# Mixture-of-experts feed-forward, one core: routed steps re-ordered, and a third of one transposition carried over DRAM

## The diff under test

A step of TensorE becomes: gate of block i, turn of g of block i-1, up of block i, the third piece of down of block i-3, the first two pieces of down of block i-2. For the first 67 blocks TensorE turns only two pieces of g. The third piece (128 rows x 96 columns) is transposed by VectorE inside squares of 32x32 and put together over DRAM: SyncE stores it, loads it back with the squares in their new places, ScalarE casts it to the high part and GpSimd subtracts for the low part. The results of down go round four banks instead of two. Gathers run nine blocks ahead instead of five, and in the order of ScalarE and VectorE the turned g comes later in the step. At the start, each group of x is issued one turn of SyncE's loop sooner, and the first two experts later.

```diff
+            def store_squares(b):
+                sp.wait_ge(s_sq, b + 1)
+                sp.dma_start(g_dram[b].rearrange("(p f) -> p f", p=P), sq[b % 2][:, 0:REST]).then_inc(s_sqst, 16)
+            def load_squares(b):
+                sp.wait_ge(s_sqst, 16 * (b + 1))
+                sp.wait_ge(s_D, UE + max(b - 1, 0))
+                sp.dma_start(gw[b % 2][0:REST, :].rearrange("p (q r) -> p q r", q=4),
+                             g_dram[b].rearrange("(q p r) -> p q r", q=4, r=32)).then_inc(s_gw[b % 2], 16)
...
+            load_x(3)
             for i in range(NG):
-                if i + 3 < NG:
-                    load_x(i + 3)
+                if i + 4 < NG:
+                    load_x(i + 4)
...
-                if i in (2, 5):
-                    load_expert((i - 2) // 3)
+                if i in (5, 6):
+                    load_expert(i - 5)
...
-            for i in range(4, NBLK):
-                turn_rows(i)
+            for i in range(5, NBLK + 2):
+                if i < NBLK:
+                    turn_rows(i)
+                if i - 5 < NSQ:
+                    load_squares(i - 5)
+                if i - 4 < NSQ:
+                    store_squares(i - 4)
...
+            def rest_low(b):
+                pool.wait_ge(s_gwh, b + 1)
+                pool.tensor_tensor(gt_l[b % 2][0:REST, REST_COLS], gw[b % 2][0:REST, :],
+                                   gt_h[b % 2][0:REST, REST_COLS].bitcast(F32), ALU.subtract).then_inc(s_gwl, 1)
...
             for i in range(NBLK):
-                if i + 5 < NBLK:
-                    pool.wait_ge(s_act, UE + i + 2)
-                    gather(i + 5)
+                if i + 1 < NSQ:
+                    rest_low(i + 1)
+                if i + AHEAD < NBLK:
+                    pool.wait_ge(s_act, UE + i + AHEAD - 4)
+                    gather(i + AHEAD)
...
-                for c in range(FC):
+                for c in range(FULL if squared(i) else FC):
                     n = P if c < FULL else REST
                     mm = pe.transpose(TB[0:n, c * P:(c + 1) * P], g[:, c * P:c * P + n], ident[:])
...
-            def e_step(i, par, e_prev, e, following):
-                e_turn_g(i - 1)
-                e_next = e_gate_up(i, par, e, following)
-                e_down(i - 1, 1 - par, e_prev)
-                return e_next
+            def e_step(i, at, es, following):
+                e_gate(i, at % 2, es[-1])
+                e_next = es[-1] if following is None else expert_of(following)
+                e_turn_g(i - 1)
+                e_up(at % 2, es[-1])
+                if not known(i, LAG_SQ) and squared(i - LAG_SQ):
+                    e_down_rest(i - LAG_SQ, at - LAG_SQ, es[-1 - LAG_SQ])
+                if not known(i, LAG):
+                    e_down(i - LAG, at - LAG, es[-1 - LAG])
+                return es[1:] + [e_next]
...
+            def rest_high(b):
+                sc.wait_ge(s_gw[b % 2], 16 * (b // 2 + 1))
+                sc.copy(gt_h[b % 2][0:REST, REST_COLS], gw[b % 2][0:REST, :]).then_inc(s_gwh, 1)
...
-                e_high(i - 1)
                 if i + 1 < NBLK:
                     r_high(i + 1)
+                if 0 <= i - LAG_SQ < NSQ:
+                    rest_high(i - LAG_SQ)
...
                 e_silu(i)
+                e_high(i - 1)
...
+            def squares_of_g(i):
+                v.wait_ge(s_g, UE + i + 1)
+                if i >= 2:
+                    v.wait_ge(s_sqst, 16 * (i - 1))
+                v.transpose(sq[i % 2][:, 0:REST].rearrange("p (q r) -> p q r", r=32),
+                            g[:, MAIN_F:F].rearrange("p (j q) -> p q j", j=32)).then_inc(s_sq, 1)
```

More of the change, by code:

```diff
@@ L57, in adaln_moe @@
     TURN = 12
+    HEAD = 5
+    LAG = 2
+    AHEAD = LAG + 7
+    DIRECT = 4
+    NSQ = NBLK - DIRECT
+    MAIN_F = FULL * P
+    LAG_SQ = LAG + 1
+    NYE = 4
     WARM = 7
@@ L79, in adaln_moe @@
     y_dram = nc.dram_tensor("y_rows", (TOPK * T + NBLKP * P, D), F32, kind="Internal").ap()
+    g_dram = nc.dram_tensor("g_squares", (NSQ, P * REST), F32, kind="Internal").ap()
     with ExitStack() as ctx:
@@ L120, in adaln_moe @@
             x1_half = [sb(f"x1_half{i}", [P, TG, 2 * D], U16, proj) for i in range(2)]
+        with ExitStack() as own:
+            sq, gw = [], []
+            for i in range(2):
+                sb(f"pad_sq{i}", [P, MAIN_F], F32, own)
+                sq.append(sb(f"sq{i}", [P, P], F32, own))
+                sb(f"pad_gh{i}", [P, GT - MAIN_F - P], F32, own)
+            for i in range(2):
+                sb(f"pad_gw{i}", [P, FC * P], F32, own)
+                gw.append(sb(f"gw{i}", [P, P], F32, own))
         gt_h = [sb(f"gt_h{i}", [P, GT], F32R) for i in range(2)]
@@ L242, in adaln_moe @@
         s_y = sem("s_y")
+        s_sq, s_sqst, s_gwh, s_gwl = sem("s_sq"), sem("s_sqst"), sem("s_gwh"), sem("s_gwl")
+        s_gw = [sem(f"s_gw{i}") for i in range(2)]
         s_sc = [sem(f"s_sc{i}") for i in range(4)]
@@ L269, in adaln_moe @@
         assert NB_AT + E <= 512
-        EG, EU, TB, YE = bank[0], bank[1], bank[2], bank[6:8]
+        EG, EU, TB, YE = bank[0], bank[1], bank[2], [bank[6], bank[7], bank[4], bank[5]]
+        REST_COLS = slice(FC * P, (FC + 1) * P)
         RT_B, TIE_AT = bank[7], NT * E
@@ L435, in _ @@
                 turn_rows(i)
+            turn_rows(4)
+            store_squares(0)
             store_base(NPG - 1)
-            for i in range(4, NBLK):
-                turn_rows(i)
+            for i in range(5, NBLK + 2):
[5 more added lines that the diff above has]
+                    store_squares(i - 4)
             def load_sums(j):
@@ L607, in _ @@
                 pool.wait_ge(s_x1st[i], 16 * (NG // 2))
-            for i in range(5):
+            def rest_low(b):
+                pool.wait_ge(s_gwh, b + 1)
+                pool.tensor_tensor(gt_l[b % 2][0:REST, REST_COLS], gw[b % 2][0:REST, :],
+                                   gt_h[b % 2][0:REST, REST_COLS].bitcast(F32), ALU.subtract).then_inc(s_gwl, 1)
+            for i in range(AHEAD):
+                if i == AHEAD - 1:
+                    rest_low(0)
                 gather(i)
             for i in range(NBLK):
-                if i + 5 < NBLK:
-                    pool.wait_ge(s_act, UE + i + 2)
-                    gather(i + 5)
+                if i + 1 < NSQ:
[3 more added lines that the diff above has]
+                    gather(i + AHEAD)
                 if 14 <= i < 14 + 4 * K:
@@ L733, in gate @@
                     pe.wait_ge(s_x1, NT)
+                elif u == UP:
+                    pe.wait_ge(s_act, UP)
                 elif u < NPRE or u > UP + 1:
@@ L755, in down @@
                     pe.wait_ge(s_fin, 2 * j)
+                if u == UP:
+                    pe.wait_ge(s_y, NBLK)
                 for t in range(TG):
@@ L821, in expert_of, with squared @@
                 return es[0]
+            def squared(i):
+                return not isinstance(i, int) or i < NSQ
             def e_turn_g(i):
                 pe.wait_ge(s_g, i + (UE + 1))
-                for c in range(FC):
+                for c in range(FULL if squared(i) else FC):
                     n = P if c < FULL else REST
@@ L828, in e_turn_g @@
                 mm.then_inc(s_gT_e, 1)
-            def e_gate_up(i, par, e, following):
-                pe.wait_ge(s_rtl, i + 1)
[L833 to L842, removed]
-                return e_next
@@ L845, in e_down @@
-            def e_down(i, par, e):
-                pe.wait_ge(s_gl, i + (UE + 1))
[L847 to L859, removed]
@@ L861, in e_step, with e_product @@
-            def e_step(i, par, e_prev, e, following):
-                e_turn_g(i - 1)
-                e_next = e_gate_up(i, par, e, following)
-                e_down(i - 1, 1 - par, e_prev)
-                return e_next
-            kept = [pe.alloc_register(f"expert{n}") for n in range(2)]
-            def keep(*es):
+            def e_product(par, e, to, c, ready):
+                for k in range(K):
+                    wh, wl = (w_all[:, h, bass.ds(e, 1), k * 2 * F + c:k * 2 * F + c + F]
+                              .rearrange("p e f -> p (e f)") for h in range(2))
+                    mm = three_pass(pe, to[:, 0:F], rt_h[par][:, k * P:(k + 1) * P], rt_l[par][:, k * P:(k + 1) * P],
+                                    wh, wl, k == 0, k == K - 1)
+                mm.then_inc(ready, 1)
@@ new lines, in e_gate, with e_up, down_chunk @@
+            def e_gate(i, par, e):
+                pe.wait_ge(s_rtl, i + 1)
+                if not known(i, 1):
+                    pe.wait_ge(s_act, i + UE)
+                e_product(par, e, EG, 0, s_G)
+            def e_up(par, e):
+                e_product(par, e, EU, F, s_U)
+            def down_chunk(par, to, c, at, e):
+                n = P if c < FULL else REST
+                cols = slice(at, at + P)
+                both = w_all[0:n, :, bass.ds(e, 1), GU + c * D:GU + (c + 1) * D].rearrange("p h e d -> p h (e d)")
```

(75 more changed lines are left out.)

## The program it belongs to

```
x = x @ W_base.T + b_base + 2 * lora(x, cond_8)          # 256 -> 256
scores = softmax(x @ gate_w.T); topk_w, topk_i = top_k(scores, 2)
combine = topk_w / topk_w.sum() * 2.5                     # at the two chosen experts
g = silu(x @ w_gate[e]) * (x @ w_up[e])                   # 256 -> 352, for each expert e
y = sum_e combine[e] * (g @ w_down[e])                    # 352 -> 256
out = x_in + y + shared(x)                                # shared: the same form, 256 -> 704 -> 256
```

## Baseline

| what | value |
|---|---|
| the profiled execution's own time | 491.92 us |
| its span on the core | 489.9 us |
| TensorE busy | 482.3 us, 98% |
| VectorE busy | 352.2 us, 72% |
| ScalarE busy | 263.0 us, 54% |
| GpSimd busy | 238.3 us, 49% |
| granted TensorE clock, mean | 0.997 |
| TensorE busy from 175 to 405 us (routed steps) | 229.91 of 230 us |
| VectorE busy from 220 to 300 us | 58.27 of 80 us |
| mean busy share of the DMA engines from 220 to 300 us | 0.46 |
| SyncE's issue of one DMA transposition of rows | 1.19 us |

### Its profile

How to read it: one execution, slowest core, us unless ns; L and a number is a source line. 1 busy time by engine, 2 the same in 40 slices (tenths; PEclk the granted TensorE clock), 3 DMA queues, 4 the chain that set the end, 5 groups by cost and what they waited for, 6 DMA issues and landing times.

```text
span 489.9 us, 9755 instructions
## 1 busy us (share of the span) xinstructions
PE 482.3 (98%) x3015; PEld 445.5 (91%) x3016; DVE 352.2 (72%) x786; ACT 263.0 (54%) x526; POOL 238.3 (49%) x245
## 2 busy tenths in 40 slices
PE   9998999999999999999999999999999999999996
PEld 8997988888888899999999999999999999888886
DVE  3776776888887457677786676767677666389896
ACT  3676877566564445565555555555555543535322
POOL 2575439565545435556776555655656652211100
PEclk9998999999999999999999999999999999999999
DMA  7799589372222235444444444444445451699932
GB/s 188 198 242 257 175 236 293 129 219 88 43 88 44 86 98 140 119 123 115 118 119 129 113 123 120 117 118 126 110 108 135 122 104 59 192 382 299 383 141 86
DMA packets 116041, 74.54 MB, mean 152 GB/s; under 512 B 76634, under 2 KB 110948, under 8 KB 116004
## 3 DMA queue, kind: packets, MB, share of 16 engines
q1 hardware_dynamic: 108800, 55.20, 40.6%
q0 software_dynamic: 6816, 18.62, 13.1%
q10 hardware_dynamic: 388, 0.27, 0.2%
HBM read 40.25 MB, written 20.32 MB: 124 GB/s over the span
## 4 chain that ended last, share of the span: by engine, by line
PE 94%; DMA 2%; DVE 1%; SPq 1%; POOL 1%; ACT 0%; issue 0%; DVEq 0%; POOLq 0%
PE bank L302 23%; PE bank L303 23%; PE bank L304 23%; PE bank L855 10%; PE bank L857 5%; PE bank L827 5%; DMA xin<-in_x_dram 2%; SPq L333 1%; PE bank L657 1%; PE bank L765 1%; PE bank L764 1%; DVE xt_w L1133 1%; POOL xt_l L553 1%; PE bank L635 0%; PE bank L783 0%; PE bank L628 0%
## 5 line engine op out<-in xcount | busy, mean ns | idle before, releaser
L602 POOL DMA_INDIRECT y_rows<-y_sb,dst_i x71 | 70.0, 985 | 75.1 <-DVE y_sb L1444 74.5
L302 PE MATMUL bank<-w_all,rt_h 128*128 x284 | 97.5, 343 | 0.0
L304 PE MATMUL bank<-w_all,rt_l 128*128 x284 | 91.5, 322 | 0.0
L303 PE MATMUL bank<-w_all,rt_h 128*128 x284 | 91.5, 322 | 0.0
L596 POOL DMA_INDIRECT rows<-x_halves,tok_i x71 | 68.8, 969 | 31.0 <-issue 21.2
L855 PE MATMUL bank<-w_all,gt_h 128*128 (+1 forms) x213 | 78.4, 398 | 0.1
L1030 ACT CAST gt_h<-bank 128x512 fp32r<-128x512 f32 (+1 forms) x47 | 27.5, 586 | 84.8 <-DVE bank L1347 76.4
L302 PE MATMUL bank<-xs_h,sg_h 128*128 128x512 f32 x176 | 70.4, 400 | 0.0
L303 PE MATMUL bank<-xs_l,sg_h 128*128 128x512 f32 x176 | 68.9, 391 | 0.0
L304 PE MATMUL bank<-xs_h,sg_l 128*128 128x512 f32 x176 | 68.7, 390 | 0.0
L1431 DVE TENSOR_TENSOR g<-bank,act 128x352 f32<-128x352 f32 x71 | 37.3, 525 | 38.1 <-ACT act L1057 35.3
(11 more groups left out here) (194 smaller groups left out, 1098.1 us busy)
## 6 DMA issues: line engine op xcount, KB each, us to landing
pick<-y_rows SPq DMA_DIRECT2D x16, 512.0 KB, 8.4
x_halves<-x_half SPq DMA_DIRECT2D x8, 512.0 KB, 3.3
xin<-in_x_dram SPq DMA_DIRECT2D x28, 128.0 KB, 3.5
w_own<-in_L_ffn_w_gate_dram SPq DMA_DIRECT2D x8, 352.0 KB, 4.2
w_own<-in_L_ffn_w_up_dram SPq DMA_DIRECT2D x8, 352.0 KB, 4.8
y_sb<-in_x_dram SPq DMA_DIRECT2D x5, 512.0 KB, 3.7
base_rows<-y_sb SPq DMA_DIRECT2D x5, 512.0 KB, 2.8
acc<-base_rows SPq DMA_DIRECT2D x5, 512.0 KB, 7.6
```

What stands on the lines that cost most here:

```text
L302: pe.matmul(o, lh, rh, start=start, stop=False, skip_group_check=skip)
L303: pe.matmul(o, lh, rl, start=False, stop=False, skip_group_check=skip)
L304: return pe.matmul(o, ll, rh, start=False, stop=stop, skip_group_check=skip)
L602: pool.indirect_dma_start(y_dram, bass.IndirectOffsetOnAxis(ap=dst_i[:, i:i + 1], axis=0), y_sb[:, i % 4, :], None).then_inc(s_sc[i % 4], 16)
```

## Expected

TensorE was taken to bound the routed steps. 490.5 us less 6.4 for the transpositions and 2 for the loads at the start gave 482 us, with a range of 475 to 495 us.

## On the chip

Slower: a run takes 1.4% more time than it did.

| | median us | runs | ratio to before | 95% interval |
|---|---|---|---|---|
| before | 490.41 (488.29 to 491.37) | 10 | | |
| after | 497.44 (493.25 to 499.15) | 9 | 1.0136 | 1.0108 to 1.0164 |

The kernel became 1.4% slower. The profiled execution of after took 495.58 us, with a span of 493.8 us. It has fewer matmuls (2948 instead of 3015) and almost the same TensorE busy time (481.9 us), so the gain went into waits and stretched steps.

A forecast was written before the change was run, and what follows sets the result against it.

The forecast's parts named there:

- What bounds the routed steps: Routed steps: TensorE, busy for 229.91 of 230 us, is the bound; only work taken out of its stream counts.
- the re-ordering: Routed steps: the new order of the step saves nothing by itself, since TensorE did not wait before.
- The size of one transposition: TensorE, 67 routed steps: one of three transpositions costs 0.08 to 0.11 us, 5.5 to 7.4 us in all, taken as 6.4.
- The hole at the start: From 40 to 50 us: loading x sooner and the experts later gives back about 2 of 4 us.
- The latency of the trip: Third piece's chain over DRAM, from product g of block b+1: 6 to 6.5 us, to fit in two steps, 6.4 us.
- The load's own time: Load of the third piece, issued by SyncE: lands 2.4 to 3.1 us later, judging by the gathers and scatters.
- The rival: Routed steps: load lands after 3.6 us, step 3.45 us, end near 499 us; slower by over 0.5% had chance 0.22.

## Looking back

### Why the prediction was wrong

The forecast was 482 us, and the kernel took 497.44 us. The main cause of the outcome is that the third piece of g came back from DRAM too late for TensorE. Its trip has no margin within three steps, and SyncE's order of DMA issues and GpSimd's place in the chain used up what there was. With the trip taken out and all else of the change kept, the kernel took 487.37 us. With the trip in as written it took 497.44 us. With the trip kept but SyncE sending the store and load ahead of the row transposition it took 487.35 us, and with VectorE doing the last subtraction on top of that, 483.19 us. Between 497.44 and 483.19 us, the ratio to before goes from 1.0136 to 0.9882, which is 12.5 us of 490.4; the mean step goes from 3.415 to 3.235 us, and 70 times that is 12.6 us.

**What bounds the routed steps.** TensorE was said to be the bound, so that only work taken out of its stream counts. That held for before (busy for 229.91 of 230 us). It also holds for the re-ordering, which was expected to save nothing: the change without the trip (487.37 us) equals the kernel before with only the loads at the start re-ordered (487.43 us).

**The size of one transposition.** I put one of the three transpositions of TensorE at 0.08 to 0.11 us, 6.4 us in all. The direction was right and the size too large. The mean step went from 3.295 us without the trip to 3.235 us with a trip that is in time: 0.06 us, over 70 steps 4.2 us. The medians give the same, 487.37 to 483.19 us, and the ratios to before (0.9953 and 0.9882) 3.5 us. Three pieces and the matmul after them take 0.49 us up to the second matmul, two pieces 0.38 us (308.82 to 309.20 in after), which is the 0.11 us. But the rest of the step came out longer: the next five matmuls, up to the first of down, took 0.79 us without the trip (301.71 to 302.50) and 0.84 us with the trip in time (302.21 to 303.05). Why they did stays open.

**The hole at the start.** About 2 us were expected back from the stretch at 40 to 50 us, in which TensorE was busy for only 7.71 us. The loads alone gave 2.6 us by the ratio 0.9947, and the granted clock from 40 to 50 us rose from 0.83 to 1.00. This was right.

**The latency of the trip.** This is the step that failed. I wrote that the chain takes 6 to 6.5 us and has to fit in two steps, 6.4 us, and then took the case in which it fits as the likeliest, without putting a price on having no margin. Where a block was followed, the chain took 5.59 us, less than I thought, and did fit, but only by 0.65 us; where the load landed later, the step was 3.49 us instead of 3.23. The load's own time was forecast at 2.4 to 3.1 us and was 1.86 to 3.14 us on the path that sets the end, so it varied by more than the margin. Disturbances reached TensorE one by one: a wait of 1.46 us at 188.15 us, where the first piece was used, and 1.89 us behind GpSimd's pause, and the mean granted clock was 0.89 over the 15 us around the latter. In the sum, this term was zero and it measured 12.6 us. With the measured terms the sum is 490.4 - 4.2 - 2.6 + 12.6 = 496.2 us, near the 497.44 us. I had also followed only the load: the store waits behind the same SyncE, and went out 2.1 us after its squares were ready.

**The rival.** The strongest way to a slower kernel was given as a load that is late in every step because of more small packets, at 3.45 us a step and 499 us. The end was close (a mean of 3.415 us, 497.44 us). The form was different, so that nearness is in part luck: most steps between 270 and 360 us took 3.20 to 3.24 us, four of the first fifteen took 3.88 to 4.94 us, and the one with GpSimd's pause took 6.89 us. And it was not chiefly the packets: with the same packets the kernel took 483.19 us, and in after gathers landed in 3.0 us, much as before (3.1 us).

**The transfers.** On the path that sets the end, the store at 199.11 us took 2.85 us from the start of its issue and the loads 1.86 to 3.14 us, for 48 KB each. The Trainium skill, in "DMA: Bandwidth & Descriptors", section "Anatomy of one DMA — SWDGE (gpsimd) path", fits a fixed cost of about 2 us to each DMA of that kind, most of it the wait until the last byte is confirmed. These transfers were issued by SyncE; the trace agrees in size, with 1.86 to 3.14 us, and no run here shows how that time is divided.

### What to carry to other kernels

Work that is moved off the bounding engine into a chain over DRAM costs it nothing only if the chain ends well ahead of its use; follow one item through every queue, the store as well as the load, and treat a chain that just fits as one that will be late. A step more of distance wants a buffer more: with two buffers and the piece used one step later, the load waited for the older block, 49.9 us in 51 waits, and the kernel took 486.75 us; what a third buffer would give was not run. Look at what an engine does now and then without harm, because a link put behind it in the same queue makes its pauses everybody's.

### What the runs showed of the hardware that was not expected

GpSimd pauses once between 356 and 369 us, in each of the eight kernels, and always ahead of the same transfer by number: 113 gathers and scatters stand before the pause in all eight, and the 114th is late. In seven it is a gather, as in the kernel before; in the kernel with the third piece used four steps behind the gate and gathers ten blocks ahead it is a scatter:

```profile
365.80 0.97 POOL L596 DMA_INDIRECT rows<-x_halves,tok_i  x1 [2.13 <-issue]
```

```profile
362.36 1.00 POOL L645 DMA_INDIRECT y_rows<-y_sb,dst_i  x1 [1.92 <-DVE y_sb L1553]
```

The pauses ahead of a gather were 2.13 us in before, 2.57 us in after, 2.70 us with SyncE's new order and 2.47 us with the subtraction on VectorE as well; for these the trace names no releaser. So the pause goes with the count of GpSimd's transfers and not with what the change added; what causes it stays open.

With SyncE's new order, an idle time of 1.65 us on TensorE up to 365.46 us stood in a stretch of 8 us with a mean granted clock of 0.79. The clock was 1.00 from 365 to 366 us and 0.50 from 367 to 369 us, so TensorE fell for a while from 2.4 to 1.2 GHz. With the third piece used four steps behind the gate, an idle time of 1.63 us up to 370.83 us was not followed by any fall (1.00 from 365 to 380 us). Against 3.235 us, the steps there became 3.4 us longer in the first case (6.16 and 3.75 us) and 1.9 us in the second (5.12 us), so the price of a wait varied by about the wait itself.

The subtraction of 96x128 values took 0.44 to 0.51 us on GpSimd in after and 0.28 us on VectorE. The Trainium skill, in "Perfetto Trace Analysis", section "Optimizing GPSIMD Operations", advises other engines where possible, as GpSimd is generally slower; these rows agree.
